# Two more tables looked up by one-hots in the first slab, ids of slab 1 loaded ahead of the weights, and another order of the last fills of a lookup

## What was changed

The last two gathered tables, of 1250 rows each, are not gathered in slab 0, where each tile has 15 gathers in place of 17. They are loaded, split and looked up by one-hots in ten chunks of 125 rows, in memory that `stage` and the tiles behind it take later; the ninth and tenth chunks lie in h1_high. The result goes into the fill (0, 4), which in slab 0 holds both tables for both tiles. For that, the order of fills is changed, in all slabs: hot unit 4 now stands before (0, 4). Both tiles' ids of slab 0 come in the first load, the ids of slab 1 are loaded ahead of the weights, and ScalarE converts them later in slab 0: the first part just before the evacuation of the first gram, the others just behind it.

In the diff the new tiles' semaphores, a few signatures and the host's code are left out.

```diff
@@ -35,6 +35,11 @@
 GATHER_TABLES = [f for f in range(SPARSE) if f not in ONE_HOT_TABLES]
 GATHERED = len(GATHER_TABLES)
 SLOTS = GATHERED
+EXTRA_TABLES = GATHER_TABLES[-2:]
+EXTRA = len(EXTRA_TABLES)
+EXTRA_ROWS = 1250
+EXTRA_CHUNKS = EXTRA_ROWS // ROW_PARTS
+assert all(VOCAB[f] == EXTRA_ROWS for f in EXTRA_TABLES)
 FEATURE_ORDER = [0] + [1 + f for f in GATHER_TABLES] + [1 + f for f in ONE_HOT_TABLES]
@@ -84,7 +89,7 @@
 UNITS = [tuple(range(t, min(t + 2, ONE_HOT))) for t in range(0, ONE_HOT, 2)]
-FILLS = [("hot", 0), ("hot", 1), (0, 0), (0, 1), ("hot", 2), (0, 2), (0, 3), ("hot", 3), (0, 4), ("hot", 4)]
+FILLS = [("hot", 0), ("hot", 1), (0, 0), (0, 1), ("hot", 2), (0, 2), (0, 3), ("hot", 3), ("hot", 4), (0, 4)]
 FILLS += [(1, b) for b in range(TILE_FILLS)]
 LOOKUP_FILLS = len(FILLS)
 assert LOOKUP_FILLS == len(UNITS) + SLAB_TILES * TILE_FILLS
@@ -136,9 +141,21 @@
     return UNITS[lo][0], UNITS[hi - 1][-1] + 1
-def bank_gathers(b):
-
-    return min(PER_BANK * (b + 1), SLOTS) - PER_BANK * b
+def bank_slots(slab, b):
+
+    slots = SLOTS - EXTRA if is_first(slab) else SLOTS
+    return max(0, min(PER_BANK * (b + 1), slots) - PER_BANK * b)
+
+
+def gathers_of_bank(slab, b):
+
+    in_first, in_others = bank_slots(FIRST, b), bank_slots(LAST, b)
+    return total(slab, 16 * in_others, 16 * in_first)
+
+
+def last_gathered_bank(slab):
+
+    return max(b for b in range(TILE_FILLS) if bank_slots(slab, b))
 def by_vector(fill):
@@ -196,6 +214,17 @@
         w1d_low = sb("w1d_low", [EMBED, HIDDEN1], f32r)
         w1d_high = sb("w1d_high", [EMBED, HIDDEN1], f32r)
+        with ExitStack() as first_slab:
+            def in_first(name, shape, dt):
+                return first_slab.enter_context(nc.sbuf_tensor(name, shape, dt))
+
+            with ExitStack() as before_extra_split:
+                extra_raw = [before_extra_split.enter_context(
+                    nc.sbuf_tensor(f"extra_raw{n}", [ROW_PARTS, EXTRA_CHUNKS * EMBED], f32))[:, :] for n in range(EXTRA)]
+            extra_low = [in_first(f"extra_low{n}", [ROW_PARTS, EXTRA_CHUNKS * EMBED], f32r) for n in range(EXTRA)]
+            extra_high = [in_first(f"extra_high{n}", [ROW_PARTS, EXTRA_CHUNKS * EMBED], f32r) for n in range(EXTRA)]
+            extra_ids_sb = in_first("extra_ids_sb", [128, EXTRA, SLAB], i16)
+            extra_rows = in_first("extra_rows", [128, EXTRA, SLAB], f16)
         stage = sb("stage", [128, BLOCK_COLS * GROUPS], f32)
         stage_v = stage[:, :].rearrange("p (c h q) -> p c h q", c=BLOCK_COLS, h=SLAB_TILES)
         dense_high = sb("dense_high", [EMBED, GROUP, SLAB_TILES, QUARTER], f32r)
@@ -289,6 +326,10 @@
             src = tables[ONE_HOT_TABLES[t]].rearrange("(p k) d -> p (k d)", k=ROW_CHUNKS)
             for part in (slice(0, EVEN_PARTS), slice(EVEN_PARTS, ROW_PARTS)):
                 queue.dma_start(raw[t][part, :], src[part, :]).then_inc(raw_loaded[t], 16)
+
+        def extra_hot(k):
+
+            return hot[:, k, :, :] if k < ROW_CHUNKS else h1_high[:, EXTRA * (k - ROW_CHUNKS):EXTRA * (k - ROW_CHUNKS + 1), :]
         def store_products(queue, tiles, samples):
@@ -326,6 +367,12 @@
                     sp.wait_ge(dense_placed, total(slab, 1))
                 sp.dma_start(dense_t[:, :], dense_by_slab[slab[1]]).then_inc(dense_loaded, 16)
+            def load_extra_table(n):
+
+                src = tables[EXTRA_TABLES[n]].rearrange("(p k) d -> p (k d)", k=EXTRA_CHUNKS)
+                for part in (slice(0, EVEN_PARTS), slice(EVEN_PARTS, ROW_PARTS)):
+                    sp.dma_start(extra_raw[n][part, :], src[part, :]).then_inc(extra_raw_loaded[n], 16)
+
             def load_hot_ids(slab, part):
                 lo, hi = part_tables(part)
@@ -364,17 +411,22 @@
                     load_dense(later(slab, 1))
                 bounce(slab)
-            sp.dma_start(idx[:, 0, :], ids[0:TILE, :]).then_inc(idx_loaded, 16)
+            sp.dma_start(idx[:, 0:SLAB_TILES, :], ids[0:SLAB, :].rearrange("(n p) f -> p n f", p=TILE)).then_inc(idx_loaded, 16)
             load_hot_ids(FIRST, 0)
             load_table(sp, 0)
             load_hot_ids(FIRST, 1)
             load_table(sp, 2)
             load_hot_ids(FIRST, 2)
-            sp.dma_start(idx[:, 1:, :], ids[TILE:, :].rearrange("(n p) f -> p n f", p=TILE)).then_inc(later_idx_loaded, 16)
             load_table(sp, 4)
             load_dense(FIRST)
             load_table(sp, 6)
+            sp.dma_start(extra_ids_sb[:, :, :], extra_ids.partition_broadcast(128)).then_inc(extra_ids_loaded, 16)
             load_table(sp, 8)
+            for n in range(EXTRA):
+                load_extra_table(n)
+            sp.dma_start(idx[:, SLAB_TILES:, :], ids[SLAB:, :].rearrange("(n p) f -> p n f", p=TILE)).then_inc(later_idx_loaded, 16)
+            for part in range(len(ID_PARTS)):
+                load_hot_ids(later(FIRST, 1), part)
             sp.dma_start(w1p.rearrange("p (c n) -> p c n", c=PAIR_CHUNKS),
                          w_inter.rearrange("(c p) n -> p c n", p=PAIR_CHUNK)).then_inc(w1p_loaded, 16)
             sp.dma_start(w2r.rearrange("p (c n) -> p c n", c=H1C),
@@ -382,8 +434,6 @@
             sp.dma_start(w1d, w_dense[0:EMBED, :]).then_inc(w1d_loaded, 16)
             sp.dma_start(w1d_again, w_dense[EMBED:2 * EMBED, :]).then_inc(w1d_loaded, 16)
             sp.dma_start(columns[:, :], unit_columns).then_inc(columns_loaded, 16)
-            for part in range(len(ID_PARTS)):
-                load_hot_ids(later(FIRST, 1), part)
             for n in range(SLABS):
                 slab_steps((0, n))
@@ -397,14 +447,14 @@
                 slab, h = divmod(tile, SLAB_TILES)
                 if tile == 0:
                     pool.wait_ge(idx_loaded, 16)
-                elif tile == 1:
+                elif tile == SLAB_TILES:
                     pool.wait_ge(later_idx_loaded, 16)
                 if slab > 0:
-                    pool.wait_ge(lookup_filled, (slab - 1) * LOOKUP_FILLS + tile_fill(h, TILE_FILLS - 1) + 1)
+                    pool.wait_ge(lookup_filled, (slab - 1) * LOOKUP_FILLS + tile_fill(h, last_gathered_bank((0, slab - 1))) + 1)
                 pool.nop(nofuse=True)
-                for n, f in enumerate(GATHER_TABLES):
+                for n, f in enumerate(GATHER_TABLES[:SLOTS - EXTRA] if slab == 0 else GATHER_TABLES):
                     nc.gpsimd.indirect_dma_start(
                         rows[h][:, n * EMBED:(n + 1) * EMBED], None, tables[f],
                         bass.IndirectOffsetOnAxis(idx[:, tile, f:f + 1], axis=0)).then_inc(
@@ -471,6 +523,16 @@
                     src = gram[fill % GRAM_BANKS][0:BLOCK, 0:4 * BLOCK_COLS].rearrange("p (q c) -> p c q", q=4)
                     nc.scalar.copy(stage_v[0:BLOCK, :, h, 4 * b:4 * b + 4], src).then_inc(gram_emptied, 1)
+            def make_extra_rows():
+                act.wait_ge(minus_first_extra_made, 1)
+                act.wait_ge(extra_ids_loaded, 16)
+                nc.scalar.activation(extra_rows[:, :, :], extra_ids_sb[:, :, :], ACT.Identity,
+                                     bias=minus_first_extra[:, 0:1]).then_inc(extra_rows_made, 1)
+
+            def split_extra_high(n):
+                act.wait_ge(extra_raw_loaded[n], 32)
+                nc.scalar.copy(extra_high[n][:, :], extra_raw[n]).then_inc(extra_high_split, 1)
+
             def split_high(t):
                 act.wait_ge(raw_loaded[t], 32)
                 nc.scalar.copy(table_high[t][:, :], raw[t]).then_inc(high_split, 1)
@@ -485,6 +547,11 @@
                 for fill in range(tile_fill(1, 0)):
                     empty(slab, fill)
                     kind, t = FILLS[fill]
+                    if is_first(slab) and (kind, t) == ("hot", 2):
+                        make_extra_rows()
+                    if is_first(slab) and (kind, t) == ("hot", 3):
+                        for n in range(EXTRA):
+                            split_extra_high(n)
                     if fill == tile_fill(0, 0):
                         place_dense(slab)
                     if kind == "hot":
@@ -492,16 +559,20 @@
                             for ahead in UNITS[t]:
                                 if ahead + SPLIT_AHEAD < ONE_HOT:
                                     split_high(ahead + SPLIT_AHEAD)
-                        if not is_last(slab):
+                        if not (is_first(slab) or is_last(slab)):
                             for part, when in enumerate((1, 3, 4)):
                                 if t == when:
                                     make_hot_rows(later(slab, 1), part)
+                if is_first(slab):
+                    make_hot_rows(later(slab, 1), 0)
                 mlp_of_previous(0)
                 if not is_first(slab):
                     act.wait_ge(products_stored, total(slab, 16 * STORES))
                 gram_evacuate(slab, 0)
                 if is_first(slab):
+                    for part in range(1, len(ID_PARTS)):
+                        make_hot_rows(later(slab, 1), part)
```

(85 more changed lines are left out.)

## The computation

```python
e = jnp.stack([tbl_0[ids[:, 0]], tbl_1[ids[:, 1]], ..., tbl_25[ids[:, 25]]], axis=1)
combined = jnp.concatenate([dense_features[:, None, :], e], axis=1)
interactions = jnp.einsum('bfd,bgd->bfg', combined, combined)
iu, ju = jnp.triu_indices(27, k=1)
z = jnp.concatenate([dense_features, interactions[:, iu, ju]], axis=1)
h = jnp.concatenate([z, dense_features], axis=1)       # 128 + 351 + 128 = 607
h = jnp.maximum(h @ W_top1 + b_top1, 0.0)              # 607 x 512
h = jnp.maximum(h @ W_top2 + b_top2, 0.0)              # 512 x 256
y = h @ W_top3                                         # 256 x 1
```

## Baseline

| what | value |
|---|---|
| time, median of 3 runs | 392.0 us (391.42 to 393.82) |
| the profiled execution: its time, and its span | 392.11 us, 390.3 us |
| busy share of the span: TensorE, VectorE, ScalarE, GpSimd | 92%, 50%, 42%, 70% |
| TensorE busy in the stretch 100 to 350 us | 245.5 us of 250 |
| gathers (L408): count, busy, idle before them by issue | 272, 272.8 us, 82.3 us |
| the matmul groups of the hot lookup and gram (L696 twice, L731) | 148.0, 144.6 and 98.1 us of busy time that overlaps |
| TensorE's granted clock in 22.6 to 28.4, 38.5 to 44.5 and 65.9 to 109.6 us | 0.71, 0.50, 1.00 |

### One profiled run, no edit

The page is one execution under the profiler, slowest core; times in us unless marked ns, Lnnn a source line. Parts: engine busy times, 40 slices in busy tenths (PEclk is TensorE's granted clock), DMA queues, the critical chain, the costliest instruction groups (busy, mean ns, idle before and its releaser), DMA issues.

```text
span 390.3 us, 8841 instructions
## 1 busy us (share of the span) xinstructions
PE 357.8 (92%) x3125; PEld 350.8 (90%) x3125; DVE 193.2 (50%) x518; ACT 162.5 (42%) x300; POOL 273.6 (70%) x279
## 2 busy tenths in 40 slices
PE   0665979999999989999999999999999999999987
PEld 0564979999999989999999989999999989999986
DVE  0497634775257541774257541774257541762113
ACT  2454474245523634355423634355423634235412
POOL 4777777777777777777777777777777777777000
PEclk9989798999999999999999999999999999999999
DMA  7999231642253423532253323532252123524030
GB/s 191 252 262 272 63 109 43 149 99 75 67 134 88 97 64 83 139 94 54 67 125 98 96 66 85 137 90 58 67 126 83 47 67 86 126 53 86 8 72 3
DMA packets 46283, 38.85 MB, mean 100 GB/s; under 512 B 32766, under 2 KB 39158, under 8 KB 46266
## 3 DMA queue, kind: packets, MB, share of 16 engines
q1 hardware_dynamic: 35418, 18.45, 19.4%
q0 software_dynamic: 8704, 17.84, 18.2%
q10 hardware_dynamic: 2144, 2.34, 2.3%
HBM read 33.06 MB, written 5.55 MB: 99 GB/s over the span
## 4 chain that ended last, share of the span: by engine, by line
POOL 52%; issue 17%; PE 17%; SPq 6%; DMA 6%; ACT 1%; DVE 0%; ACTq 0%; POOLq 0%
POOL rows L408 52%; PE lookup L696 6%; SPq L291 5%; PE gram L731 5%; DMA hot_ids<-ids 3%; PE lookup L712 2%; DMA pair_products<-stage 1%; DMA inter<-pair_products 1%; PE mlp L755 1%; PE mlp L756 1%; PE mlp L757 1%; DMA rows<-tbl,idx 1%; PE mlp L826 0%; SPq L335 0%; PE lookup L833 0%
## 5 line engine op out<-in xcount | busy, mean ns | idle before, releaser
L408 POOL DMA_INDIRECT rows<-tbl,idx x272 | 272.8, 1003 | 85.9 <-issue 82.3
L696 PE MATMUL lookup<-hot,table_high 125*128 125x256 f32 x576 | 148.0, 296 | 16.7 <-DVE table_low L575 13.1
L570 DVE TENSOR_SCALAR hot<-hot_rows 128x512 fp32r<-128x512 f16 (+1 forms) x320 | 109.5, 409 | 106.8 <-PE lookup L696 97.5
L696 PE MATMUL lookup<-hot,table_low 125*128 125x256 f32 x576 | 144.6, 289 | 0.0
L696 PEld LDWEIGHTS lookup<-hot,table_high 125*128 125x128 f32 x576 | 114.3, 198 | 18.5 <-issue 13.0
L696 PEld LDWEIGHTS lookup<-hot,table_low 125*128 125x128 f32 x576 | 114.3, 198 | 0.0
L731 PE MATMUL gram<-emb 128*104 128x104 f32 x1024 | 98.1, 257 | 1.1 <-ACT emb L279 0.6
L731 PEld LDWEIGHTS gram<-emb 128*104 128x104 f32 x1024 | 96.9, 174 | 1.6 <-issue 1.6
L472 ACT COPY stage<-gram 104x416 f32<-104x416 f32 x128 | 64.8, 506 | 33.4 <-PE gram L731 33.0
L279 ACT COPY emb<-lookup 128x512 f32<-128x512 f32 (+1 forms) x40 | 21.8, 544 | 104.1 <-PE lookup L696 97.0
L712 PE MATMUL lookup<-ident,rows 128*128 128x128 f32 x272 | 39.6, 277 | 10.8 <-ACT emb L282 9.0
(11 more groups left out here) (77 smaller groups left out, 277.6 us busy)
## 6 DMA issues: line engine op xcount, KB each, us to landing
pair_products<-stage SPq DMA_DIRECT2D x28, 169.0 KB
rows<-tbl,idx POOLq DMA_INDIRECT x272, 2.6
raw<-tbl SPq DMA_DIRECT2D x5, 448.0 KB
hot_ids<-ids SPq DMA_DIRECT2D x8, 256.0 KB
inter<-pair_products SPq DMA_DIRECT2D x16, 117.0 KB
raw<-tbl ACTq DMA_DIRECT2D x4, 448.0 KB
hot_ids<-ids SPq DMA_DIRECT2D x8, 192.0 KB, 3.3
hot_ids<-ids SPq DMA_DIRECT2D x8, 128.0 KB, 3.4
```

What stands on the lines that cost most here:

```text
L408: nc.gpsimd.indirect_dma_start(rows[h][:, n * EMBED:(n + 1) * EMBED], None, tables[f], bass.IndirectOffsetOnAxis(idx[:, tile, f:f + 1], ax ...
L570: nc.vector.tensor_scalar(hot[:, k, 0:n, :], hot_rows[:, first:first + n, :], float(k), None, ALU.is_equal).then_inc(hot_made, 1)
L696: last = nc.tensor.matmul(lookup[fill % LOOKUP_BANKS][:, n * SLAB:(n + 1) * SLAB], part[t][:, k * EMBED:(k + 1) * EMBED], hot[0:ROW_PARTS, ...
```

## A guess before measuring

The prediction took GpSimd's gathers and TensorE to pace the kernel at nearly the same rate. Fill order 11.9 plus slab 0 3.5 minus row waits 4.4 gave 11.0 us more: 403.0 us, range 397.5 to 407.5.

## Timing with the edit

New time over old: 1.0223, so slower.

The changed kernel took 401.63 us (median of 4 runs, 399.37 to 402.78), the kernel before 392.62 us (391.42 to 393.82): a ratio of 1.0223, 95% interval 1.0189 to 1.0257, some 9.0 us slower. The profiled executions have spans of 400.9 and 390.3 us, so the traces have 10.6 us to explain. The profiled execution of the changed kernel was the slowest of its four, 402.78 us.

The account below looks back on a forecast made before the run.

Parts of the forecast that it names:

- The order of fills: Slabs 1 to 7: copy of (0, 4) behind hot unit 4 delays VectorE's splits and layer 1, 1.7 us each, 11.9 us.
- Slab 0: Wait for ids goes, but extra matmuls, splits and one-hots come behind unit 4; slab 1 starts 3.5 us later.
- At most 4.4 us to be had from TensorE's waits for rows: TensorE's waits: 1.7 us for rows plus about 2.8 us put down to copies, at most 4.4 us to take back.
- GpSimd 5.2 us ahead by four gathers: GpSimd, issuing a gather every 1.31 us, gets 5.2 us ahead by four gathers fewer.
- The way to the other side: Row waits hide in TensorE's busy time, GpSimd alone paces, splits fit slack: 387 us; faster by over 1% given 0.07.

## Looking back

### Why the prediction was right, and where its steps missed

The forecast of 403 us held: 401.63 us were measured, against 392.62 before. The direction and both causes were forecast; three sizes were off, and they partly offset each other. The main cause of the slowdown is that TensorE's own path grew, by more than the rows' lateness had been worth, in two places. First, in every slab after the first, VectorE empties the bank (0, 4) before it splits the products for layer 1; with the last unit of the hot lookup now ahead of that bank the splits came 1.7 us too late, seven times, 11.8 us in the traces. With the splits put first in the changed kernel, and nothing else touched, the time fell from 401.6 to 390.5 us. Second, slab 0 grew by the extra lookup: without its splits, one-hots and matmuls the changed kernel took 390.7 us. Against both stand the waits for rows that went away, 7.3 us. Either cause alone is larger than the whole loss of 9.0 us, so undoing either one brought the time back to that of the kernel before, and a little below.

Point by point:

- **The order of fills, forecast to hold the splits of the products up by 1.7 us in seven slabs, 11.9 us gross: held.** The first quarter of layer 1 went from 1.43 to about 3.1 us in each of seven slabs, 11.8 us. The page "TensorE: Matmul & The Clock Gate" of the Trainium skill, section "Architectural detail", says that VectorE's queue is strictly first in, first out, while TensorE's can pull weight loads ahead. By that rule the splits cannot pass a copy that waits, and the trace agrees: VectorE sat idle 1.53 us ahead of the copy with the splits behind it.
- **Slab 0, forecast to let slab 1 start 3.5 us later: missed, 7.8 us in the traces, 5.7 of them the change's.** The other 2.0 us came ahead of the first transposes of slab 0, where executions of equal code differ by as much. The mechanism was there: no more wait for ids, TensorE idle before the extra matmuls (3.3 us), and 4.0 us of waiting for ScalarE's copies in place of 1.55 us. The forecast gave no separate size for the extra lookup. Counted from the first transposes of slab 0 to the start of slab 1, it took 43.2 us in the changed kernel, 32.7 us in the changed kernel without the extra lookup, and 37.4 us before: the lookup cost 10.4 us, and the rest of the change (earlier loads, later conversions, four transposes and gathers fewer) won 4.7 us. The large parts of it are the 3.3 us of idle time and the 40 matmuls, 6.9 us at a granted clock of 0.75. At a spacing of 0.12 us, that of the full clock, 40 matmuls take 4.8 us; the first of them also came in pairs about 0.33 us apart, behind VectorE's one-hots. So the 2.1 us above 4.8 are partly that and partly the clock.
- **At most 4.4 us to be had from TensorE's waits for rows: missed, 7.3 us.** That bound was read from idle times, and from a busy share over 98% (of slabs 1 to 6; in slab 7 it was 94%). The transposes of the last three banks of tile 1 lasted about 2.3 us in most slabs and 0.9 us when the rows were there, but only 4.4 of the 7.3 us were shown as idle. The forecast took the waits put down to copies to be for late rows as well; this is borne out, as they went together with the others. Without any such wait the same work of a slab takes 42.4 us. The trace before, for slab 6, and then the changed kernel's:

```profile
316.16 1.38 PE L712 MATMUL lookup<-ident,rows 128*128 128x128 f32 x8
...
318.27 0.32 PE L712 MATMUL lookup<-ident,rows 128*128 128x128 f32 x1 [0.73 <-ACT emb L282]
```

```profile
327.53 1.15 PE L805 MATMUL lookup<-ident,rows 128*128 128x128 f32 x9
```

  Before, these nine transposes and their waits last 2.3 us, to 318.48, of which 0.73 us is called idle and put down to a copy; the gather of the last rows had begun at 315.57, and the three ahead of it landed 2.4 to 2.6 us after their start, so I estimate its rows at about 318.1. In the changed kernel the nine take 0.9 us, to 328.43. The page "Perfetto Trace Analysis" of the Trainium skill, section "Identifying the Most-Contended Engine", warns that the busy share of matmuls is not a good measure of how close TensorE is to roofline. The trace agrees: here the share was 98% in a slab of 43.9 us that the same work fills in 42.4 us once rows are early.
- **GpSimd 5.2 us ahead by four gathers: missed, and without effect.** It began slab 1's gathers 1.2 us earlier than before (50.07 against 51.30) and the last tile's 0.9 us earlier. The larger first load of ids held it up 4.5 us in place of 3.3, and its 30 gathers of slab 0 came 1.46 us apart in place of 1.37. The spacing is in part chance: with the same loads it began slab 1's gathers at 48.77 with the splits put first, and at 47.93 without the extra lookup. With four gathers left out of the kernel before and no other loads added, it was 4.1 us ahead at the last tile, and the time fell by 3.5 us. In the changed kernel TensorE, later by 7.8 us at slab 1 and slower by 1.7 us a slab, no longer waited for rows, so the lost lead cost nothing.
- **The way to the other side, 387 us by row waits hidden in TensorE's busy time and splits that fit into slack: half true.** Some of the waits were hidden, 2.9 of 7.3 us, and gathers alone left out gave 388.7 us. But the splits had no slack to fit into.
- **The sum.** 11.9 + 3.5 - 4.4 = 11.0 us was forecast; the traces show 11.8 + 7.8 - 7.3 and 1.7 us less elsewhere, 10.6 us. Without the 2.0 us of spread in slab 0 that is 8.6 us, and the medians differ by 9.0. Slab 0 was sized too low by 2.2 us, the waits for rows too low by 2.9 us on the other side, and the 1.7 us elsewhere, 0.9 of them in slab 7, weren't forecast; no run isolates them. So the total came out close in part by luck.

Why the new order alone is cheap and in the changed kernel dear: on the kernel before, swapping the two fills and nothing else cost 2.5 us, because TensorE would have waited for rows all the same. Once slab 1 starts late, nothing is left for the wait to hide behind, and the same delay of the splits is worth 11.2 us when it is undone. What a change to the kernel before with earlier loads, splits first and no extra lookup would give wasn't tried.

### What to carry to other kernels

A fill order shared by all slabs was changed for the sake of one: before moving a step in a shared list, look at each in-order engine for what stands behind the step that now comes later. Where two engines run at nearly one pace, price a change by start times and by the length of the same work with its inputs early, not by busy shares; and count what the replacement costs the other engine, since four gathers were worth 3.5 us here and the lookup that replaced them 10.4 by the traces. A wait's cost isn't a constant: it hides behind another until that one is gone.

### What was not expected of the hardware

Of the short waits between matmuls, a part was inside TensorE's busy time. The slab of 43.9 us before shows 43.04 us busy, and the slab with the same number of matmuls and early rows, in the changed kernel with splits first, 42.50 us of busy time in a stretch of 42.50 us. So of the 1.4 us that the slab before is longer, 0.5 us is called busy:

```profile
283.90:326.40 42.50, 42.50 (x388) 42.27 (x387) 22.49 (x63) 18.77 (x36) 32.43 (x34) 1.00 0.31 77
```

The clock fell in the middle of steady work: the extra matmuls began at the full clock after 3.3 us without work, as fast as the one-hots came, slowed after 1.7 us to a spacing of 0.21 us, the lower of the two levels (1.2 GHz), and came back to 0.12 us, 2.4 GHz, at 50.4:

```profile
45.59 0.28 PE L820 MATMUL lookup<-hot,extra_low 125*128 125x256 f32 x1
...
49.54 0.41 PE L820 MATMUL lookup<-hot,extra_low 125*128 125x256 f32 x1
49.76 0.41 PE L820 MATMUL lookup<-hot,extra_high 125*128 125x256 f32 x1
...
50.62 0.28 PE L820 MATMUL lookup<-hot,extra_low 125*128 125x256 f32 x1
```

In the kernel with the splits put first the same matmuls, after the same idle time, ran at the lower level from their second on until 50.2, and took 7.8 us in place of 6.9; but the second gram of slab 0 then took 7.2 us in place of 8.5. So in one execution the loss fell on work well behind the first matmuls after the idle time, and in another at once. The same code also reached slab 1 at 73.64 and at 71.79 in these two executions, and the kernel before spread over 4 us in 24 runs; the start of slab 1 in a single trace is good to about 2 us.
